# A chain of two attentions and two expert layers: one block, with every stage cut into two halves of the tokens

### What does this kernel compute?

```python
x = L0_attn_a_x                                                    # (1, 1024, 256)
x = x + _L0_attn_a_ref(_layernorm(x), Wq, Wk, Wv, Wo)              # causal by blocks of 128
x = x + _L0_ffn_ref(_layernorm(x), gate_w, w_gate, w_up, w_down)
x = x + _L0_attn_b_ref(_layernorm(x), Wq, Wk, Wv, Wo)              # window of 128 and 4 sinks
x = x + _L0_ffn_ref(_layernorm(x), gate_w, w_gate, w_up, w_down)
x = x + _L1_attn_a_ref(_layernorm(x), ln_w, ln_b, W_in, W_out)     # all keys, a norm inside
x = x + _L1_ffn_ref(_layernorm(x), W_up, W_down, W_gate, W_expert)
x = x + _L1_attn_b_ref(_layernorm(x), ...)                         # latent attention
x = x + _L1_ffn_ref(_layernorm(x), W_up, W_down, W_gate, W_expert)

# the experts
probs = softmax(x @ gate_w)                                        # (1024, 64)
top_vals, top_idx = top_k(probs, 8); top_vals /= sum(top_vals)     # rw: these weights, else 0
g, u = einsum('th,ehi->tei', x, w_gate), einsum('th,ehi->tei', x, w_up)
out = einsum('tei,eih->th', silu(g) * u * rw[:, :, None], w_down)
```

### What was edited?

Loading, the first two attentions, both expert layers and the projections of the third attention become one block with one instruction stream for each engine. The tokens are cut into halves of 512 throughout. x is loaded in two halves, the first of them ahead of all else; normalization, projection, parts and stacks are done for one half, then the other. Parts and stacks have one DRAM region and one SBUF tile for each half, so that a row of a head is a piece of 1 KB, and stacks are read for four heads at a time. The order of (group of heads, half) becomes (0,0), (1,0), (0,1), (1,1), and the same for groups 2 and 3; where the keys of a half are all in that half, the first phases wait for the stacks of that half alone. The output projection, normalization and routing logits of the first half are issued inside the last two phases of the attention (`hook`), the first half's routing weights go through DRAM ahead of the second's, and an expert group runs its three units of the first half before those of the second. Behind the experts the first half is normalized and projected while the second is still summed. The two norms ahead of the third attention become one, with the affine step in the copy out of PSUM. The third attention itself, in a block behind the first, has the new order of phases and the new stacks.

The core of the diff:

```diff
+    PHASES = [(0, 0), (1, 0), (0, 1), (1, 1), (2, 0), (3, 0), (2, 1), (3, 1)]
...
+        self.parts_dram = nc.dram_tensor(f"{tag}_parts_dram", (2, PARTS, cfg.chunks, P, HALF), BF16, kind="Internal").ap()
...
+        order = [j for c in range(QC) for j in ([c, QC + c] if c < cfg.k_chunks else [c])]
+        self.units = [(h, j) for h in range(2) for j in order]
...
+    def store(self, sp, n):
+        h, j, rows, _ = self.where(n)
+        sp.wait_ge(self.part1, n + 1)
+        sp.wait_ge(self.part2, n + 1)
+        sp.wait_ge(self.part3, n + 1)
+        sp.dma_start(self.parts_dram[h, :, j, 0:rows, :].rearrange("a p t -> p a t"),
+                     self.part[h][0:rows, :, j, :]).then_inc(self.parts_stored, 16)
+
+    def stack(self, sp, h, g, stored):
+
+        cfg, kv = self.cfg, self.cfg.kv_heads
+        sp.wait_ge(self.parts_stored, 16 * stored)
+        c, r = g // 2, 64 * (g % 2)
+        keys = (0, kv) if kv < HEADS and g == 0 else (4 * g, 4 * g + 4) if kv == HEADS else None
+        for s, (pq, pk) in enumerate(PAIRS):
+            rows = slice(s * HD, (s + 1) * HD)
+            sp.dma_start(self.qs[h][rows, 4 * g:4 * g + 4, :],
+                         self.parts_dram[h, pq, c, r:r + 64, :].rearrange("(h d) t -> d h t", d=HD)).then_inc(self.stacked[h][g // self.by], 16)
+            if keys:
+                r0 = keys[0] % 8 * HD
+                sp.dma_start(self.ks[rows, keys[0]:keys[1], h * HALF:(h + 1) * HALF],
+                             self.parts_dram[h, pk, QC + keys[0] // 8, r0:r0 + (keys[1] - keys[0]) * HD, :].rearrange(
+                                 "(h d) t -> d h t", d=HD)).then_inc(self.stacked[h][g // self.by], 16)
+
+    def wait_stacked(self, pe, p):
+
+        cfg = self.cfg
+        g, h = cfg.PHASES[p]
+        halves = range(2) if cfg.keys_ahead(h) else range(1)
+        if cfg.kv_heads == HEADS:
+            for k in halves:
+                pe.wait_ge(self.stacked[k][g], 16 * (2 * len(PAIRS) + (k == 0 and g == 0)))
+        else:
+            for k in halves:
+                pe.wait_ge(self.stacked[k][0], 16 * (3 * len(PAIRS) + (k == 0)))
+            if g // 2:
+                pe.wait_ge(self.stacked[h][1], 16 * 2 * len(PAIRS))
+
...
+    @staticmethod
+    def of(u):
+
+        return u % 12 // 6, u % 3, u % 6 // 3
+
...
+    def load_rows_of_half(self, sp, r, h):
+        cols = slice(h * HALF, (h + 1) * HALF)
+        for j, e, a, b in self.spans:
+            sp.dma_start(self.rw[0][a:b, j, cols], self.rw_dram[r][e:e + 1, cols].broadcast_to([b - a, HALF])
+                         ).then_inc(self.r_first[h], 16)
+
...
-        def stack(sp, some):
-
-            for n, (h, j) in some:
-                sp.wait_ge(part3, n + 1)
-                sp.wait_ge(part2, n + 1)
-                sp.wait_ge(part1, n + 1)
-                sp.dma_start(parts_dram[:, j, 0:rows_of[j], h * HALF:(h + 1) * HALF].rearrange("a p t -> p a t"),
-                             part[0:rows_of[j], :, j, h * HALF:(h + 1) * HALF]).then_inc(parts_stored, 16)
-                c = j - QC if j >= QC else j
-                if h == 0 or (j < QC and c < cfg.k_chunks):
-                    continue
-                sp.wait_ge(parts_stored, 16 * (n + 1))
-                for g, (pq, pk) in enumerate(PAIRS):
-                    todo = [(qs, pq, c)]
-                    if c < cfg.k_chunks:
-                        todo.append((ks, pk, QC + c))
-                    for dst, which, i in todo:
-                        heads = rows_of[i] // HD
-                        h0 = 8 * c
-                        sp.dma_start(dst[g * HD:(g + 1) * HD, h0:h0 + heads, :],
-                                     parts_dram[which, i, 0:rows_of[i], :].rearrange("(h d) t -> d h t", d=HD)
-                                     ).then_inc(stacked[c], 16)
-
...
+        self.a = Projection(core, ATT_A, PLACES_AB, wo=core.xi[:, 6:8, :])
+        self.b = Projection(core, ATT_B, PLACES_AB, wo=core.bwo)
+        self.c = Projection(core, ATT_C, PLACES_C)
+        acc = core.xn[:, 4:8, :].rearrange("p (a t) d -> p a (t d)", a=2)
+        self.attends = [Attend(core, p.cfg, p.qs, p.ks, p.v, PLACES_AB, acc) for p in (self.a, self.b)]
+
+        self.early = [{"turn": (6, 7), "copy": (6, 7), "first": (7, 0), "second": (7, 1), "norm": (7, 2),
+                       "xT": (7, 4), "logits": (7, 6), "begin": (7, 6)},
+                      {"turn": (6, 2), "copy": (6, 2), "first": (6, 3), "second": (6, 4), "norm": (6, 5),
+                       "xT": (7, 1), "logits": (7, 3), "begin": (7, 3)}]
...
+    def sync(self, sp):
+        core, start, moe = self.core, self.start, self.moe
+        start.load_x(sp, 0)
+        start.load_ident(sp)
+        self.a.load(sp)
+        start.load_x(sp, 1)
+        start.load_rest(sp)
+        sp.wait_ge(core.ones_made, 1)
+        self.a.ones_of_keys(sp)
+        self.stacks_by_halves(sp, self.a)
+        self.a.load_wo(sp)
+        moe.load_gate(sp)
+        moe.load_first_group(sp)
+        self.rows_and_groups(sp, 0)
+
+        sp.wait_ge(moe.weighted, moe.unit(moe.TURNS, 0))
+        self.b.ones_of_keys(sp)
+        self.stacks_by_halves(sp, self.b)
+        moe.load_gate(sp)
+        moe.load_first_group(sp)
+        self.rows_and_groups(sp, 1)
+
+        c = self.c
+        for n in range(2 * c.per_half):
+            c.store(sp, n)
+        c.ones_of_keys(sp)
+        for g in range(4):
+            for h in range(2):
+                c.stack(sp, h, g, 2 * c.per_half)
+        c.load_wo(sp)
+
+    def stacks_by_halves(self, sp, proj):
+        for n in range(2):
+            proj.store(sp, n)
+        for g in (0, 1):
+            proj.stack(sp, 0, g, 2)
+        for n in (2, 3, 4):
+            proj.store(sp, n)
+        for g in (0, 1):
+            proj.stack(sp, 1, g, 5)
+        proj.store(sp, 5)
+        for h in range(2):
+            for g in (2, 3):
+                proj.stack(sp, h, g, 6)
+
...
+    def layer_of_tensor(self, pe, r, proj):
+
+        norm, out, moe, attend, early = self.norm, self.out, self.moe, self.attends[r], self.early[r]
+        E = self.EARLY
+        use = 1 + 2 * r
+
+        def hook(p, j):
+            if (p, j) == early["turn"]:
+                if r == 0:
+                    pe.wait_ge(attend.max_done, attend.maxima)
+                pe.wait_ge(attend.ctx_stored, 6)
+                out.turn(pe, r, 0, E, attend.ctxs)
+            if (p, j) == early["first"]:
+                if r == 0:
+                    pe.wait_ge(proj.wo_loaded, 16)
+                out.project(pe, r, 0, E, proj.wo)
+            if (p, j) == early["second"]:
+                out.project(pe, r, 2, E, proj.wo)
+            if (p, j) == early["xT"]:
+                norm.turn(pe, use, 0, E)
+            if (p, j) == early["logits"]:
+                norm.wait_stored(pe, use, 0)
+                moe.logits(pe, r, 0, 1)
+
+        attend.tensor(pe, proj.wait_stacked, hook)
+        first = moe.TURNS * r
+        pe.wait_ge(attend.ctx_stored, 8)
+        out.turn(pe, r, 1, (4, 5), attend.ctxs)
...
+        norm.turn(pe, use, 1, (6, 7))
+        pe.wait_ge(moe.rows_copied, 2 * r + 1)
+        moe.gate_up(pe, r, first, 1)
+        norm.wait_stored(pe, use, 1)
+        moe.logits(pe, r, 1, 6)
+        moe.down(pe, first, 0, first=True)
+        moe.gate_up(pe, r, first, 2)
+        moe.down(pe, first, 1)
+        moe.turn_rows(pe, r, 1, 7)
+        moe.gate_up(pe, r, first, 3)
+        moe.down(pe, first, 2)
+        moe.gate_up(pe, r, first, 4)
+        pe.wait_ge(moe.rows_copied, 2 * r + 2)
...
+    def norm_behind_experts(self, dve, r):
+
+        norm, moe = self.norm, self.moe
+        use = 2 + 2 * r
+        norm.spread(dve, use, 0)
+        norm.invert(dve, use, 0)
+        for t in range(4):
+            norm.scale(dve, use, t)
+        norm.store_vector(dve, use, 0, 1, (4, 5))
+        for t in (4, 6):
+            moe.add(dve, r, t)
+            dve.wait_ge(moe.added, 4 * r + t // 2 + 1)
+            norm.gather(dve, use, t)
+            norm.gather(dve, use, t + 1)
+        norm.spread(dve, use, 1)
+        norm.invert(dve, use, 1)
+        for t in range(4, 8):
+            norm.scale(dve, use, t)
...
 def program(nc, dram):
     with ExitStack() as ctx:
         core = Core(nc, ctx, dram)
-        start(core)
-        attention(core, "a", ATT_A, lambda load: normalize(core, "n1", core.x, core.xn, load=load))
-        moe(core, "e1", lambda load: normalize(core, "n2", core.x, core.xn, load=load))
+        first = First(core)
+        first.build()
         core.clear_semaphores()
-        attention(core, "b", ATT_B, lambda load: normalize(core, "n3", core.x, core.xn, load=load))
-        moe(core, "e2", lambda load: normalize(core, "n4", core.x, core.xn, load=load))
-        core.clear_semaphores()
-        normalize(core, "n5", core.x, core.xn, turn=False)
-        inner = (core.row["L1_attn_a_ln_w"], core.row["L1_attn_a_ln_b"])
```

(293 more changed lines are left out.)

1751 lines of the change are left out of this document (1017 added, 734 removed).

### What did one profiled run look like?

One profiled execution on the slowest core, in us unless ns is written; L12 is line 12 of the kernel. 1 busy time (PEld: TensorE's weight loads), 2 busy tenths in 40 slices (PEclk: granted clock), 3 DMA queues, 4 the chain that ended last, 5 costly groups with the idle time before them and its releaser, 6 DMA issues. The chain is left out here.

```text
span 2191.0 us, 30217 instructions
## 1 busy us (share of the span) xinstructions
PE 1876.8 (86%) x10553; PEld 1279.1 (58%) x10553; DVE 1089.0 (50%) x1877; ACT 900.6 (41%) x1872; POOL 653.0 (30%) x513
## 2 busy tenths in 40 slices
PE   4499689999998498699999995399996679999997
PEld 3133367887886255588888873023335447777776
DVE  4476334444444354444444447387734425555533
ACT  1177433333332265333333331168861125555431
POOL 2000246656662100466566642100000132332300
PEclk9599889999999699699999997589997559999998
DMA  2700154444430700434444410930002200000000
GB/s 80 104 1 1 40 133 101 112 121 111 104 90 0 108 2 7 116 101 114 123 108 105 103 36 22 140 34 1 1 1 46 67 0 1 1 1 1 2 1 20
DMA packets 128442, 123.91 MB, mean 57 GB/s; under 512 B 81480, under 2 KB 108240, under 8 KB 128176
## 3 DMA queue, kind: packets, MB, share of 16 engines
q1 hardware_dynamic: 128336, 122.51, 24.9%
HBM read 113.83 MB, written 8.65 MB: 56 GB/s over the span
## 5 line engine op out<-in xcount | busy, mean ns | idle before, releaser
L667 DVE TENSOR_TENSOR e_inner_lo<-e_inner_b,e_inner_hi 128x512 fp32r<-128x512 f32 x192 | 251.4, 1309 | 391.7 <-ACT e_inner_hi L614 391.7
L647 POOL TENSOR_TENSOR e_wsilu<-e_silu_b,e_rw 128x512 f32<-128x512 f32 x192 | 261.9, 1364 | 211.8 <-ACT e_silu_b L621 158.6
L554 PE MATMUL psum<-e_x_hi,e_w_hi 128*128 128x512 f32 x768 | 305.4, 398 | 6.2 <-DVE e_inner_b L678 4.9
L554 PE MATMUL psum<-e_x_lo,e_w_hi 128*128 128x512 f32 x768 | 300.9, 392 | 0.0
L554 PE MATMUL psum<-e_x_hi,e_w_lo 128*128 128x512 f32 x768 | 300.4, 391 | 0.0
L621 ACT ACTIVATE e_silu_b<-psum 128x512 f32<-128x512 f32 x192 | 114.7, 597 | 364.5 <-PE psum L554 364.5
L655 POOL TENSOR_TENSOR e_w_lo<-e_w_raw,e_w_hi 128x384 fp32r<-128x384 f32 x180 | 215.4, 1197 | 134.2 <-ACT e_w_hi L608 112.8
L1202 DVE TENSOR_REDUCE c_mx<-psum 128x1 f32<-128x1024 f32 x128 | 151.3, 1219 | 62.8 <-PE psum L1079 62.8
L554 PEld LDWEIGHTS psum<-e_x_hi,e_w_hi 128*128 128x128 f32 x768 | 145.5, 189 | 48.6 <-DVE e_inner_b L678 18.7
L554 PEld LDWEIGHTS psum<-e_x_hi,e_w_lo 128*128 128x128 f32 x768 | 145.3, 189 | 31.1
L554 PEld LDWEIGHTS psum<-e_x_lo,e_w_hi 128*128 128x128 f32 x768 | 145.6, 190 | 29.5
(11 more groups left out here) (322 smaller groups left out, 3321.2 us busy)
## 6 DMA issues: line engine op xcount, KB each, us to landing
e_rw<-e_rw_dram SPq DMA_DIRECT2D x64, 384.0 KB, 5.8
e_rw<-e_rw_dram SPq DMA_DIRECT2D x64, 256.0 KB, 5.4
e_w_raw<-in_L_ffn_w_gate SPq DMA_DIRECT2D x64, 192.0 KB, 2.6
e_w_raw<-in_L_ffn_w_up SPq DMA_DIRECT2D x64, 192.0 KB, 2.6
e_w_raw<-in_L_ffn_w_down SPq DMA_DIRECT2D x32, 384.0 KB, 3.5
e_rw<-e_rw_dram SPq DMA_DIRECT2D x64, 128.0 KB, 5.3
a_qs<-a_parts_dram SPq DMA_DIRECT2D x12, 256.0 KB, 9.3
b_qs<-b_parts_dram SPq DMA_DIRECT2D x12, 256.0 KB, 9.2
```

Source lines behind the costliest of these rows:

```text
L554: last = nc.tensor.matmul(bank[u % 2][:], parts.up_or_gate(a, s, which, k, j), parts.x[b][:, k, h * HALF:(h + 1) * HALF], start=(n == 0), ...
L647: nc.gpsimd.tensor_tensor(wsilu[:, u % 2, :], silu[:, u % 2, :], rw[:, s, j, h * HALF:(h + 1) * HALF], ALU.mult).then_inc(weighted, 1)
L667: nc.vector.tensor_tensor(inner_parts[1][:, u % 3, :], inner[:, u % 2, :], inner_parts[0][:, u % 3, :], ALU.subtract).then_inc(low_made, 1)
```

### How fast was the old version?

| | before |
|---|---|
| median of 3 runs | 2195.18 us (2195.17 to 2196.2) |
| the profiled execution | 2192.79 us, span 2191.0 us |
| TensorE matmul busy | 1876.8 us, 86% of the span |
| VectorE, ScalarE, GpSimd busy | 1089.0, 900.6, 653.0 us |
| mean granted clock of TensorE | 0.912 |

### What happened to the run time?

Faster: a run takes 4.0% less time than it did.

The changed kernel takes 2110.84 us (median of 4 runs, 2108.84 to 2113.11) against 2195.69 us before (median of 4): a ratio of 0.960 (95% interval 0.9589 to 0.9614). It is 85 us faster, where the sum had 116 us. The two profiled executions, which took 2192.79 and 2113.11 us, lie 80 us apart, and what follows accounts for these 80 us: TensorE's busy time fell by 9 us (1876.8 to 1867.6 us), so some 70 us are time in which TensorE had been waiting.

The account below looks back on a forecast made before the run. TensorE was taken to set the time, with gains only in five stage-boundary stretches totalling 320 us: 30 + 18 + 18 + 24 + 34 = 124 us, less about 8, giving 2079 us, 8 in 10 between 2045 and 2118 us.

Parts of the forecast that it names:

- The start: Before the first score: waiting only for half of x, and half the stack bytes going first, cut about 84 to 54 us.
- The ways into the experts: Ahead of each expert stage: routing of the first half moves into the attention, 42 to 24 and 40 to 22 us.
- 8 us given back: Loss of about 8 us set against the gains, for moved work inside the attentions and waits on second halves.
- Behind the first experts: Between first experts and second attention: first half normalized early and stack wait shortened, 60 to 36 us.
- Ahead of the third attention: Stretch before the third attention, stacks waited for 23.1 us: early normalization and shorter stack wait, 94 to 60 us.
- The strongest way to the other side: Stack reads: 1 KB pieces take as long as 2 KB, half rate starves attentions, about 2205 us; slower given 0.04.

### Why the gain was forecast right in kind and too large by 31 us

**The main cause of the gain.** 2079 us were forecast (2045 to 2118) and 2110.84 us measured. Most of what fell away was TensorE's waiting at the ends of stages: of the 80 us between the two profiled executions 9 are busy time (1876.8 to 1867.6 us). What fell were the stretches in which one stage ended for all tokens before the next began: 33.1 us at the start, 25.5 us between the first experts and the second attention, 11.7 and 13.0 us in the two spans from an attention's first score to the end of its experts. About half of this was tried by itself. With the first phases of the first two attentions made to wait for the stacks of both halves the kernel took 2136.43 instead of 2110.84 us: 26 us come from beginning on the stacks of one half. With the first half's way to the experts issued at the attention's end it took 2127.12 us: 16 us come from hiding that way. The rest, some 40 us if these two add up, is shared by the new order of loads, the single block without ends between its steps, the projection and normalization by halves and the merged norms; these were not tried apart.

**The start (84 to 54 us forecast): right.** The first score came at 49.1 instead of 82.1 us. x was loaded in halves with the first half ahead of all other loads, and TensorE's first matmul came at 7.6 instead of 20.2 us; the last wait for stacks fell from 15.6 to 6.7 us. Where the first phases wait for the stacks of both halves, 14.5 of the 33.1 us are lost again.

**The ways into the experts (42 to 24 and 40 to 22 us, with 8 us given back): near in sum by luck.** Two terms were mis-sized, and the errors cancel. TensorE's way from the attention's last transposes to the first expert matmul nearly vanished (41.6 to 6.7 us, 43.7 to 7.4 us), 71 us where 36 were forecast. But the attentions grew by 10.3 and 11.5 us and the expert layers by 13.0 and 11.9 us, 47 us where 8 were forecast: the first half's projection, norm and logits now run inside the one and the second half's way inside the other. Net 24.6 us were won where 28 were forecast. The early issue was worth its cost: with the same work issued at the end of the attentions the kernel took 16 us more.

**Behind the first experts (60 to 36 us): right.** 58.7 became 33.2 us. Where the first phases wait for the stacks of both halves, 13 us of this are lost again.

**Ahead of the third attention (94 to 60 us): this step failed.** The stretch went from 95.3 to 96.7 us. The 35 us that were not won here (34 forecast, 1.5 lost) are as much as the whole shortfall, which is 31 us by the medians and 36 us by the two profiled executions. The work ahead of the wait did get shorter, by 20.8 us up to the last transposes; the wait is the term that came out wrong. The forecast took the shorter stacks of four heads for a shorter wait. But the change also put all stack reads of the third attention into the block before it, and behind that block stands a barrier which the sync engine reaches only after it has issued 96 reads and one load, one every 0.47 us: 47.8 us. TensorE waited 58.0 us for the barrier, where before it had waited 12.1 us for the end of the projection's block and then 23.1 us for stacks, of which the forecast named only the second. With the reads of the last three groups of heads moved into the third attention's own block, the wait for the barrier was 21.9 us, the first score came 61 us after the experts' end, as the sum had it, the third attention itself took no longer (224.0 us), and the kernel took 2074.78 us. The diff showed both the loop over all groups and the block that ends behind it; what the sum left out was that an engine which only issues transfers can be the last one at a barrier.

**The strongest way to the other side: did not occur.** If a 1 KB piece took as long as a 2 KB piece, stacks would have run at half of the former 113 GB/s. They ran at 121 GB/s. The 2205 us given for that case had no sum behind them. The Trainium skill, in "DMA: Bandwidth & Descriptors", section Specifications, puts the smallest transfer for full rate at 512 B; both sizes lie above that, and this trace agrees that halving a 2 KB piece costs no rate.

### What carries over to other kernels?

When a stage boundary is a chain of latencies (norm, projection, DRAM round trip), cutting the tokens into halves pays on the bottleneck engine, but count what comes back inside the neighbouring stages: here two thirds of what the ways into the experts lost (47 of 71 us). Where transfers for the next stage are issued ahead of a barrier, count the issues: the barrier waits for the last one, so leave ahead of it only what the next stage's first step needs and issue the rest behind it. Read such a wait by its releaser: a matmul that waits for the end of a block, and not for a DMA, is not waiting for data.

### What did the runs show of the hardware?

- The sync engine issued a stack read every 0.47 us, for 64 KB in the kernel after as for 256 KB in the one before (there at 1379.72, 1380.19, 1380.67 us and on). At 64 KB that is 139 GB/s at most (64 KB / 0.47 us), little above the 121 GB/s at which the stacks moved; reads cut smaller still would be limited by their issue (an estimate from these two numbers).
- TensorE went on 2.0 us after the sync engine's last issue in the block ended (1325.27 to 1327.29 us for its first weight load, and 1288.94 to 1290.96 us with most reads moved behind the barrier).
- Stacks move at 113 to 121 GB/s with the 16 DMA engines busy throughout (a mean share of 1.07 and 1.18), each read writing 16 neighbouring partitions. The stores of the parts that follow these reads in the kernel before, 1 KB pieces out of 128 partitions, move at 377 GB/s (1408.50 to 1412.00 us), so it is not the size of the pieces alone that holds the reads at a third of that. What bounds them was not tried. The Trainium skill, in "SBUF — State Buffer", section "Door 1: The DMA port swizzle", lets four partitions share a port slot, so that 16 neighbours reach 4 of 16 ports; a quarter of its 436 GB/s is an estimate of 109 GB/s. The measured rates lie a little above it; the reads for the next pair of parts, in flight at the same time, go to the next 16 partitions. No run here spread the rows of one read over more partitions.
